# One adaLN-attention-FFN layer on eight cores: layer products of 32 columns, the mixing package on ScalarE's queue, another blend, and tile 1's values behind tile 0's scores

## The chip, the cores and the metric

The kernel runs as one program on the 8 cores of one Trainium2 chip. Each core computes 8 of the 64 samples by itself; no core waits for another. The metric is the device time of the slowest core in microseconds (us). Three timed executions of the kernel before gave 59.18, 59.08 and 59.08 us, median 59.08.

## The reference

For each of 64 samples (32 channels by 512 positions) a small network turns a 128-element condition into eight mixing weights, and these blend eight 32 by 32 channel-mixing matrices. The mixed activations go through an attention with a latent key/value projection, then a grouped convolution with a feed-forward layer and a gated low-rank part.

```python
h   = gelu(cond @ W0 + b0); h = gelu(h @ W1 + b1)      # [64,128], two layers
att = softmax(h @ W2 + b2)                             # eight weights per sample
mixed = einsum('boi,bih->boh', einsum('bk,koi->boi', att, weight), x) + (att @ bias_k)[:, :, None]
q = rope(mixed @ Wq); lat = mixed @ Wc; k = rope(lat @ Wk); v = lat @ Wv
x = x + softmax(q @ k.T / 4) @ v @ Wo                  # 32 heads of 16
y = conv1d(x, weight, groups=4) + cond @ c_weight.T + fside_S_0
x = x + y @ W.T + b + sum_e 2 * softmax(y @ Wr.T)[e] * (y @ A[e].T @ Bm[e].T)
```

## The kernel before

A core holds its 8 samples as two tiles t = 0, 1 of 4 samples; 4 samples times 32 channels fill the 128 partitions. The program is written by hand: each engine has its own list of instructions in a fixed order, and semaphores (`wait_ge`, `then_inc`) tie the lists together. Nothing is scheduled automatically, so the order around the change is what is written: lines 514 to 578 for TensorE (PE), 737 to 794 for VectorE (DVE), 877 to 949 for ScalarE (ACT), 970 to 992 for GpSimd (POOL), and 239 to 263 for SyncE (SP), which issues nearly all loads.

The stages that the change touches, in order of time:

- **Loads.** SP issues `first`, `mixing`, `x_tok`, `latent_w`, the first half of `wq`, `tables`, the second half of `wq`, and then the late weights (lines 239 to 249). ACT issues only `condition` (line 877). The `mixing` package holds the eight kernels, the bias rows, the 0/1 mask `own_batch`, the context weights and the `quarter` masks.
- **The condition network** (`condition_mlp`, lines 271 to 289). PE first runs six filler matmuls (`keep_clock`, line 269), then the product of the first layer (L277), written 16 times side by side to fill 128 columns although 8 columns are read. Between the layers stand the bias products of the logits (L273) and two short fillers of 256 columns. ACT applies Gelu to the product (L882, L885), then loads the table for Exp (L888).
- **The blend** (lines 591 to 614). For each tile DVE multiplies the eight kernels by the eight unnormalized weights (L596), sums over the eight (L601), takes a reciprocal (L605) and lays the result into a block-diagonal `mix_blk` (L610). The product has 34 groups of eight: 32 kernels, one of ones (the sum of the weights) and one that picks a row's own weight for the bias. POOL scales the bias with it (`bias_blk`, L958), and PE multiplies it by a constant (L313).
- **Projections.** PE mixes the channels (L303), forms the latent (L322), keys (L355, L356) and queries (L328 for tile 0; L337, L342, L347 for tile 1, in high and low parts). DVE applies the rotary embedding with the cosines and sines of `tables`. PE turns keys and queries (L387, L378, L379), ACT copies them out (`k_blk` L827, `q_t` L832) and copies the values (`value_copy`, L816), which SP then spreads over `val_blk` by eight small DMAs (L257).
- **Scores.** PE forms the scores of a tile (L400) when its `q_t`, its four `k_blk` and its values' copy are ready. DVE subtracts the maximum (L660, L664), ACT exponentiates (L837), PE turns the result (L411) and multiplies by the values (L424).

Of the kernel before, what the change touches and what calls it, by code (L numbers as in the profile page):

```python
# [8 lines left out]
BATCH, C, F = 64, 32, 512  # L9
# [27 lines left out]
BLENDED = {"kernels": C, "sum": 1, "own_weight": 1}  # L37
MIXING = {"mix": (C + 2) * KMIX, "bias_rows": C, "own_batch": NB, "cw_t": C, "side": C, "quarter": HH}
# [18 lines left out]
def build(nc, first, condition, mixing, x_tok, latent_w, wq, tables, wo, late, wf, wlora, out):  # L57
# [10 lines left out]
    with ctx:  # L68
# [45 lines left out]
        mix_max, mix_inv = sb("mix_max", [P, T]), sb("mix_inv", [P, T])  # L114
        blended_cols, blended = columns(BLENDED)
        mix_prod, mix_all, mix_blk = sb("mix_prod", [P, T, blended, KMIX]), sb("mix_all", [P, T, blended]), sb("mix_blk", [P, T, NB, C])
        bias_own, bias_blk = sb("bias_own", [P, NB, C]), sb("bias_blk", [P, T, NB, C])
        mix_bias = sb("mix_bias", [P, T, P])
# [84 lines left out]
        mix_prod_ready, mix_all_ready, mix_ready = sem("mix_prod_ready"), sem("mix_all_ready"), sem("mix_ready")  # L203
        bias_own_ready, bias_blk_ready = sem("bias_own_ready"), sem("bias_blk_ready")
# [60 lines left out]
        def _(pe):  # L265
# [5 lines left out]
            def condition_mlp():  # L271
# [8 lines left out]
                keep_clock(bank(0, A), 1, F // 2)  # L280
# [300 lines left out]
        def _(dve):  # L581
# [9 lines left out]
            weights_of = mixing_part("mix").rearrange("p (o k) -> p o k", k=KMIX)  # L591

            def blend(t):

                dve.wait_ge(weight_ready, t + 1)
                dve.tensor_tensor(mix_prod[:, t, :, :], weight[:, t, :].unsqueeze(1).to_broadcast([P, blended, KMIX]),  # L596
                                  weights_of, ALU.mult).then_inc(mix_prod_ready, 1)
# [5 lines left out]
            def mix_reciprocal(t):  # L603
                dve.wait_ge(mix_all_ready, t + 1)
                dve.reciprocal(mix_inv[:, t:t + 1], mix_all[:, t, blended_cols["sum"]]).then_inc(mix_inv_ready, 1)  # L605

            def mix_blocks(t):

                dve.wait_ge(mix_inv_ready, t + 1)
                dve.scalar_tensor_tensor(mix_blk[:, t, :, :],  # L610
                                         mix_all[:, t, blended_cols["kernels"]].unsqueeze(1).to_broadcast([P, NB, C]),
                                         mix_inv[:, t:t + 1],
                                         mixing_part("own_batch").unsqueeze(2).to_broadcast([P, NB, C]),
                                         ALU.mult, ALU.mult).then_inc(mix_ready, 1)
# [182 lines left out]
        def _(act):  # L797
# [79 lines left out]
            act.dma_start(condition_sb[:, :], condition).then_inc(condition_in, 16)  # L877
            act.wait_ge(ones_set, 1)
# [36 lines left out]
            value_copy(1)  # L915
            query_copy(0)
            key_blocks(1, range(3, HH))
            wo_high(0)
            wo_high(1)
            wo_high(2)  # L920
# [31 lines left out]
        def _(pool):  # L952
            def bias_blocks(t):

                if t == 0:
                    pool.wait_ge(bias_own_ready, 1)
# [137 lines left out]
```

## Time and profile before

| | before |
|---|---|
| median of 3 timed executions | 59.08 us (59.08 to 59.18) |
| the profiled execution's own time | 58.96 us |
| its span, slowest core | 57.1 us (8 cores: 56.9 to 57.1) |
| PE busy / DVE busy / ACT busy / POOL busy, slowest core | 50.7 / 31.7 / 29.4 / 25.1 us |
| longest item of the chain that ended last | DMA of `tables_sb`, 21% of the span |
| PE in the chain | 53% of the span |

The span runs from the first to the last instruction of a core in one profiled execution; the device time also holds what lies before and after it, here 58.96 - 57.1 = 1.9 us. Busy time of an engine is the union of its instructions; a busy PE may still be waiting inside its pipeline, and weight loads are listed apart (PEld). A bracket such as `[0.20 <-DVE k_rot L650]` says how long the engine stood idle before the row, and who released it.

### The profile page before, as it was taken

The numbers are of one execution on the slowest core, as the hardware profiler recorded it, in microseconds if no ns is written. First come the engines' busy times: TensorE is split into PE (matmuls) and PEld (weight loads), VectorE is DVE, ScalarE is ACT, GpSimd is POOL, SyncE is SP. The second block draws the span as 40 slices with busy tenths as digits, with TensorE's granted clock in tenths as the row PEclk, the third lists the DMA queues.
The fourth block names the chain that finished last, engine by engine and source line by source line (L and its number), as shares of the span: only waits on it lengthen the run. The fifth ranks groups of instructions, "written<-read, shape, count | busy, mean of one in ns | idle before, by whom it ended". The sixth has DMA issues, their size and how long they took to land.

```text
span 57.1 us, 1533 instructions; the slowest of 8 cores (56.9 to 57.1 us)
## 1 busy us (share of the span) xinstructions
PE 50.7 (89%) x640; PEld 38.8 (68%) x640; DVE 31.7 (55%) x71; ACT 29.4 (51%) x64; POOL 25.1 (44%) x25
## 2 busy tenths in 40 slices
PE   4999858999989999974989799999999999999910
PEld 1366617988346676663866566786798999999900
DVE  2000389785599590299699531858286332447530
ACT  1812910354979996995975890095502404243100
POOL 6900706999299991069980009019960000000000
PEclk9999999999999999999999999999999999999998
DMA  0784999899999996153000000000000000000252
GB/s 0 165 86 176 327 241 207 183 309 414 417 378 329 304 237 103 58 124 92 6 0 11 0 0 0 0 6 11 6 0 0 0 11 0 0 0 0 98 177 93
DMA packets 3431, 6.53 MB, mean 114 GB/s; under 512 B 382, under 2 KB 2430, under 8 KB 3168
## 3 DMA queue, kind: packets, MB, share of 16 engines
q1 hardware_dynamic: 2992, 6.10, 37.0%
q10 hardware_dynamic: 432, 0.33, 1.8%
q8 instruction: 5, 0.08, 0.7%
q14 instruction: 2, 0.02, 0.1%
HBM read 5.35 MB, written 0.52 MB: 103 GB/s over the span
## 4 chain that ended last, share of the span: by engine, by line
PE 53%; DMA 21%; DVE 11%; SPq 4%; ACT 3%; issue 3%
DMA tables_sb<-in_tables 21%; PE ps L473 10%; PE ps L450 4%; PE ps L439 4%; PE ps L445 4%; PE ps L489 4%; PE ps L483 4%; PE ps L494 4%; PE ps L328 3%; PE ps L387 3%; DVE prob L664 2%; DVE s_max L660 2%; PE ps L400 2%; PE ps L347 2%; PE ps L342 2%
## 5 line engine op out<-in xcount | busy, mean ns | idle before, releaser
L963 POOL TENSOR_TENSOR wf_lo<-wf_raw,wf_hi 128x548 fp32r<-128x548 f32 x4 | 5.4, 1356 | 7.2 <-ACT wf_hi L893 7.2
L967 POOL TENSOR_TENSOR wo_lo<-wo_raw,wo_hi 128x512 fp32r<-128x512 f32 x4 | 5.0, 1284 | 3.2 <-ACT wo_hi L897 3.2
L473 PE MATMUL ps<-late_sb,x_ph 128*128 128x128 f32 x48 | 5.8, 277 | 0.0
L473 PEld LDWEIGHTS ps<-late_sb,x_ph 128*128 128x128 f32 x48 | 5.6, 192 | 0.3 <-issue 0.2
L963 POOL TENSOR_TENSOR wq_lo<-wq_sb,wq_hi 128x512 fp32r<-128x512 f32 x4 | 5.0, 1278 | 1.2 <-ACT wq_hi L893 1.2
L269 PE MATMUL ps<-const-bfloat16-1.0 128*128 128x512 bf16 (+1 forms) x12 | 4.5, 503 | 0.8 <-PEq L1086 0.8
L827 ACT ACTIVATE k_blk<-ps,mixing_sb 128x512 f32<-128x512 f32 x8 | 4.9, 699 | 0.0
L328 PE MATMUL ps<-wq_sb,hid 128*128 128x512 f32 x8 | 3.8, 592 | 0.0
L982 POOL MEMSET val_blk<- 128x4352 f32 x1 | 3.7, 3721 | 0.0
L303 PE MATMUL ps<-mix_blk,x_in 128*128 128x128 f32 x16 | 2.5, 287 | 0.8 <-DVE mix_blk L610 0.8
L642 DVE TENSOR_TENSOR q_rot<-ps,tables_sb 128x512 f32<-128x512 f32 x2 | 1.4, 692 | 3.0 <-PE ps L347 2.4
L303 PEld LDWEIGHTS ps<-mix_blk,x_in 128*128 128x128 f32 x16 | 2.1, 191 | 1.3 <-DVE mix_blk L610 1.3
L660 DVE TENSOR_REDUCE s_max<-ps 128x16 f32<-128x512 f32 x4 | 2.7, 683 | 0.4 <-PE ps L400 0.4
L702 DVE TENSOR_TENSOR conv_lo<-ps,conv_hi 128x512 fp32r<-128x512 f32 x2 | 1.4, 691 | 2.9 <-ACT conv_hi L856 2.9
L400 PE MATMUL ps<-k_blk,q_t 64*32 64x128 f32 x128 | 2.3, 273 | 0.7 <-issue 0.7
L269 PEld LDWEIGHTS ps<-const-bfloat16-1.0 128*128 128x128 bf16 x12 | 1.4, 124 | 2.2 <-issue 1.9
L489 PE MATMUL ps<-wf_lo,conv_hi 128*128 128x292 f32 (+1 forms) x16 | 2.9, 302 | 0.0
L664 DVE TENSOR_TENSOR prob<-ps,s_max 128x512 f32<-128x512 f32 x4 | 2.8, 691 | 0.1
L411 PE MATMUL ps<-tables_sb,prob 128*128 128x128 f32 x16 | 2.4, 283 | 0.5 <-ACT prob L837 0.5
L837 ACT ACTIVATE prob<-prob 128x512 f32<-128x512 f32 x4 | 2.5, 626 | 0.6 <-DVE prob L664 0.6
L856 ACT ACTIVATE conv_hi<-ps 128x512 fp32r<-128x512 f32 x2 | 1.2, 598 | 3.1 <-PE ps L473 3.1
L483 PE MATMUL ps<-wf_hi,conv_hi 128*128 128x292 f32 (+1 forms) x16 | 2.8, 295 | 0.0
(122 smaller groups left out, 119.8 us busy)
## 6 DMA issues: line engine op xcount, KB each, us to landing
wf_raw<-in_wf SPq DMA_DIRECT2D x1, 1096.0 KB, 17.3
wq_sb<-in_wq SPq DMA_DIRECT2D x2, 512.0 KB, 11.5
wo_raw<-in_wo SPq DMA_DIRECT2D x1, 1024.0 KB, 13.7
val_blk<-val SPq DMA_DIRECT2D x8, 68.0 KB, 3.9
x_in<-in_x_tok SPq DMA_DIRECT2D x1, 512.0 KB, 6.7
latent_sb<-in_latent_w SPq DMA_DIRECT2D x1, 512.0 KB, 8.2
tables_sb<-in_tables SPq DMA_DIRECT2D x1, 336.0 KB, 11.9
out<-q_rot SPq DMA_DIRECT2D x2, 128.0 KB, 1.8
```

What stands on the lines that cost most here:

```text
L269: pe.matmul(acc[:, 0:width], busy[:, 0:P], busy[:, 0:width], start=True, stop=True)
L303: mm = pe.matmul(ps_hid(t)[:, q * P:(q + 1) * P], x_in[:, t, q * M:(q + 1) * M], mix_blk[:, t, :, :].rearrange("r b o -> r (b o)"), start= ...
L328: mm = pe.matmul(ps_q(0), hid[:, 0, q, :], wq_sb[:, q, :], start=(q == 0), stop=(q == NP - 1))
L473: mm = pe.matmul(ps_y(t)[:, b * P:(b + 1) * P], x1_ph[:, t, b, d:d + M], wconv[:, d, :], start=False, stop=(d == 2), skip_group_check=True)
L483: pe.matmul(ps_outer(t, n), conv_hi[:, t, q, :], wf_hi[:, q, outer_columns(n)], start=(q == 0), stop=False)
L489: pe.matmul(ps_outer(t, n), conv_hi[:, t, q, :], wf_lo[:, q, outer_columns(n)], start=False, stop=False)
L660: dve.tensor_reduce(s_max[:, t, own(half)], score_rows(t, half), AX.X, ALU.max).then_inc(s_max_ready, 1)
L664: dve.tensor_tensor(prob[:, t, own(half), :], score_rows(t, half), s_max[:, t, own(half)].unsqueeze(2).to_broadcast([P, SLOTS, C]), ALU.su ...
L827: act.activation(k_blk[:, t, e, :, :].rearrange("p c n -> p (c n)"), ps_tk(t), ACT.Copy, scale=mixing_part("quarter")[:, e:e + 1]).then_in ...
L963: pool.tensor_tensor(lo[:, n, :], raw[:, n, :], hi[:, n, :].bitcast(f32), ALU.subtract).then_inc(lo_ready, 1)
L967: pool.tensor_tensor(wo_lo[:, c, :], wo_raw[:, c, :], wo_hi[:, c, :].bitcast(f32), ALU.subtract)\
L982: pool.memset(val_blk[:, :, :, :, :], 0.0).then_inc(blocks_cleared, 1)
```

## The change

It has five parts.

1. The products of the two layers are written over 32 columns instead of 128, and the filler matmul of 256 columns between the first layer's bias product and the second layer goes.
2. The `mixing` package is issued by ACT, behind `condition`, instead of by SP ahead of `x_tok`. It is 368 instead of 376 columns wide.
3. The blend has 32 groups instead of 34. The sum of the weights comes from ScalarE's accumulator beside the exponential; one reciprocal serves both tiles; a mask of 8 elements is multiplied by it (`own_inverse`); `mix_blk` is a product of two tensors. The own weight is picked by POOL (`pick_own`, 16 columns, once both tiles' weights are there) and summed by DVE (`own_weight`), and both `bias_blk` wait for that.
4. PE's list: `values(1)` stands behind `scores(0)` instead of ahead of the turn of tile 0's queries.
5. ACT's list: `value_copy(1)` stands behind the third `wo_high` instead of ahead of `query_copy(0)`; `wo_high(0)` stands ahead of `query_copy(0)`.

DVE at the blend. Before, `mix_prod`, `mix_all`, `mix_inv`, `mix_blk` are product, sum, reciprocal and block-diagonal weights of one tile:

```order
L588 TENSOR_REDUCE mix_max<-ps 128x1 x2
L596 TENSOR_TENSOR mix_prod<-weight,mixing_sb 128x272
L601 TENSOR_REDUCE mix_all<-mix_prod 128x34
L605 RECIPROCAL mix_inv<-mix_all 128x1
L610 SCALAR_TENSOR_TENSOR mix_blk<-mix_all,mix_inv,mixing_sb 128x128
```

And now, at the same place:

```order
L587 TENSOR_REDUCE mix_max<-ps 128x1 x2
L599 TENSOR_TENSOR mix_prod<-weight,mixing_sb 128x256
L592 RECIPROCAL mix_inv<-mix_sum 128x2
L604 TENSOR_REDUCE mix_all<-mix_prod 128x32
L608 TENSOR_TENSOR own_inv<-mixing_sb,mix_inv 128x8
L620 TENSOR_REDUCE picked<-pick_prod 128x2
L615 TENSOR_TENSOR mix_blk<-mix_all,own_inv 128x128
```

Tile 0 has six instructions instead of four, one of which waits for POOL; tile 1 has three instead of four.

PE around tile 1's queries. Before, L369 is `values(1)`, L387 the turn of tile 0's queries, L347 the last part of tile 1's queries, L400 a tile's scores:

```order
L342 MATMUL ps<-wq_lo,conv_hi 128x512 x4
L369 MATMUL ps<-tables_sb,lat 32x128 x16
L387 MATMUL ps<-tables_sb,q_rot 128x128 x4
L347 MATMUL ps<-wq_hi,conv_lo 128x512 x4
L400 MATMUL ps<-k_blk,q_t 32x128 x32
L378 MATMUL ps<-tables_sb,q_rot 128x128
```

Now, with line numbers one lower:

```order
L341 MATMUL ps<-wq_lo,conv_hi 128x512 x4
L386 MATMUL ps<-tables_sb,q_rot 128x128 x4
L346 MATMUL ps<-wq_hi,conv_lo 128x512 x4
L399 MATMUL ps<-k_blk,q_t 32x128 x32
L368 MATMUL ps<-tables_sb,lat 32x128 x16
L377 MATMUL ps<-tables_sb,q_rot 128x128
```

The 32 products of `values(1)` moved behind the last part of tile 1's queries and tile 0's scores, and still stand ahead of the turn of tile 1's queries (L378, now L377).

ACT at the same time. Before, `val` is `value_copy(1)`, `q_t` a `query_copy`:

```order
L827 ACTIVATE k_blk<-ps,mixing_sb 128x512 x7
L816 ACTIVATE val<-ps 128x16x16 x2
L832 ACTIVATE q_t<-ps 128x512
L827 ACTIVATE k_blk<-ps,mixing_sb 128x512
L897 ACTIVATE wo_hi<-wo_raw 128x512 x3
L832 ACTIVATE q_t<-ps 128x512
```

Now:

```order
L837 ACTIVATE k_blk<-ps,mixing_sb 128x512 x7
L909 ACTIVATE wo_hi<-wo_raw 128x512
L842 ACTIVATE q_t<-ps 128x512
L837 ACTIVATE k_blk<-ps,mixing_sb 128x512
L909 ACTIVATE wo_hi<-wo_raw 128x512 x2
L826 ACTIVATE val<-ps 128x16x16 x2
L842 ACTIVATE q_t<-ps 128x512
```

One `wo_high` went ahead of tile 0's `query_copy`, and the copy of tile 1's values went behind the third `wo_high`, just ahead of tile 1's `query_copy`.

```diff
-MIXING = {"mix": (C + 2) * KMIX, "bias_rows": C, "own_batch": NB, "cw_t": C, "side": C, "quarter": HH}
+MIXING = {"mix": C * KMIX, "bias_rows": C, "pick": KMIX, "own_batch": NB, "cw_t": C, "side": C, "quarter": HH}
...
-        PAD = P // B
+        PAD = C // B
-        ps_mid1, ps_mid2 = bank(T - 1, A)[:, 0:P], bank(T - 1, BB)[:, 0:P]
+        ps_mid1, ps_mid2 = bank(T - 1, A)[:, 0:PAD * B], bank(T - 1, BB)[:, 0:PAD * B]
...
-            sp.dma_start(mixing_sb[:, :], mixing).then_inc(mixing_in, 16)
             sp.dma_start(x_in[:, :, :], x_tok).then_inc(x_loaded, 16)
...
                 second_bias(0)
-                keep_clock(bank(0, A), 1, F // 2)
                 pe.wait_ge(condition_in, 16)
...
-            values(1)
             turn(0, q_roped, q_rot, ps_tq(0), q_turned)
             queries_low()
             scores(0)
+            values(1)
             turn_sum(1, q_parts, q_rot, q_sin, ps_tq(1), q_turned)
...
+            def mix_reciprocal():
+                dve.wait_ge(weight_ready, T)
+                dve.reciprocal(mix_inv[:, :], mix_sum[:, :]).then_inc(mix_inv_ready, 1)
...
+            def own_inverse():
+                dve.wait_ge(mix_inv_ready, 1)
+                dve.tensor_tensor(own_inv[:, :, :], mixing_part("own_batch").unsqueeze(1).to_broadcast([P, T, NB]),
+                                  mix_inv[:, :].unsqueeze(2).to_broadcast([P, T, NB]), ALU.mult).then_inc(own_inv_ready, 1)
...
+            def own_weight():
+                dve.wait_ge(pick_prod_ready, 1)
+                dve.tensor_reduce(picked[:, :], pick_prod[:, :, :], AX.X, ALU.add).then_inc(picked_ready, 1)
...
-            for t in range(T):
-                blend(t)
-                blend_sum(t)
-                mix_reciprocal(t)
-                mix_blocks(t)
+            blend(0)
+            mix_reciprocal()
+            blend_sum(0)
+            own_inverse()
+            own_weight()
+            mix_blocks(0)
+            blend(1)
+            blend_sum(1)
+            mix_blocks(1)
...
             act.dma_start(condition_sb[:, :], condition).then_inc(condition_in, 16)
+            act.dma_start(mixing_sb[:, :], mixing).then_inc(mixing_in, 16)
...
-                act.activation(weight[:, t, :], ps_logit(t), ACT.Exp, bias=mix_max[:, t:t + 1]).then_inc(weight_ready, 1)
+                act.activation(weight[:, t, :], ps_logit(t), ACT.Exp, bias=mix_max[:, t:t + 1],
+                               accum_out=mix_sum[:, t:t + 1]).then_inc(weight_ready, 1)
...
+            def pick_own():
+                pool.wait_ge(weight_ready, T)
+                pool.tensor_tensor(pick_prod[:, :, :], weight[:, :, :], mixing_part("pick").unsqueeze(1).to_broadcast([P, T, KMIX]),
+                                   ALU.mult).then_inc(pick_prod_ready, 1)
```

## Rows read from the trace of the kernel before

**Rows 1.** Spans and TensorE clock of two cores.
```profile
core 0: 57.1 us, clock 0.997
core 6: 57.1 us, clock 1.000
```

**Rows 2.** Chain of waits, core 0: start us, length us, what.
```profile
3.07 11.89 DMA tables_sb<-in_tables
...
21.79 0.60 PE ps L369 x32
...
22.97 0.94 PE ps L347 x4
...
24.63 0.61 DVE q_sin L645
...
27.11 1.18 PE ps L400 x63
```

**Rows 3.** Timeline of PE, core 0: start, length, instructions [idle before].
```profile
0.78 2.72 PE L269 MATMUL ps<-const-bfloat16-1.0 128*128 128x512 bf16 x6 [0.78 <-PEq L1086]
3.29 0.63 PE L277 MATMUL ps<-first_sb 128*128 128x128 f32 x2
3.72 0.63 PE L273 MATMUL ps<-first_sb,ones 128*128 128x128 f32 x2
...
5.95 0.71 PE L288 MATMUL ps<-condition_sb,mid_rows 128*128 128x128 f32 x4 [0.17 <-DVE mid_rows L584]
...
6.95 1.03 PE L269 MATMUL ps<-const-bfloat16-1.0 128*128 128x512 bf16 x4
8.81 0.71 PE L303 MATMUL ps<-mix_blk,x_in 128*128 128x128 f32 x4 [0.82 <-DVE mix_blk L610]
9.49 0.46 PE L313 MATMUL ps<-bias_blk,even_share 128*128 128x128 f32 x2
...
17.15 0.63 PE L387 MATMUL ps<-tables_sb,k_rot 128*128 128x128 f32 x4 [0.20 <-DVE k_rot L650]
...
25.28 0.33 PE L378 MATMUL ps<-tables_sb,q_rot 128*128 128x128 f32 x1 [0.29 <-DVE q_sin L645]
```

**Rows 4.** Timeline of ACT, core 0.
```profile
5.58 1.28 ACT L888 ACT_TABLE_LOAD   x1
6.88 0.42 ACT L888 ACTIVATE weight<-ps,mix_max 128x8 f32<-128x8 f32 x2
...
17.81 4.16 ACT L827 ACTIVATE k_blk<-ps,mixing_sb 128x512 f32<-128x512 f32 x7
22.50 0.66 ACT L816 ACTIVATE val<-ps 128x256 f32<-128x256 f32 x2 [0.53 <-PE ps L369]
...
26.41 0.60 ACT L832 ACTIVATE q_t<-ps 128x512 f32<-128x512 f32 x1 [0.64 <-PE ps L379]
```

**Rows 5.** Timeline of DVE, core 0.
```profile
7.25 0.44 DVE L596 TENSOR_TENSOR mix_prod<-weight,mixing_sb 128x272 f32<-128x272 f32 x1 [0.39 <-ACT weight L888]
...
8.40 0.35 DVE L610 SCALAR_TENSOR_TENSOR mix_blk<-mix_all,mix_inv,mixing_sb 128x128 f32<-128x128 f32 x1
8.67 0.43 DVE L596 TENSOR_TENSOR mix_prod<-weight,mixing_sb 128x272 f32<-128x272 f32 x1
```

**Rows 6.** Timeline of POOL, core 0.
```profile
5.66 0.71 POOL L976 TENSOR_TENSOR ctx_prod<-first_sb,mixing_sb 128x256 f32<-128x256 f32 x1 [2.76 <-DMA mixing_sb<-in_mixing]
6.33 0.39 POOL L978 TENSOR_TENSOR bias_own<-mixing_sb 128x128 f32<-128x128 f32 x1
8.55 0.79 POOL L958 TENSOR_SCALAR bias_blk<-bias_own,mix_all,mix_inv 128x128 f32<-128x128 f32 x1 [1.83 <-DVE mix_inv L605]
```

**Rows 7.** Line 865, core 0: reading ScalarE's accumulator, ns min/median/max.
```profile
L865 ACT ACTIVATION_READ_ACCUMULATOR g_exp<-ps,g_max x2: 192/192/192, 49.5 to 51.2; 128x1 f32 x2
```

**Rows 8.** Line 257, core 0, 22 to 27 us: tile 1's spreading DMAs.
```profile
L257 SPq DMA_DIRECT2D val_blk<-val x4: 585/602/602, 23.2 to 25.1; - x4
DMA to landing us min/median/max: 2.1/2.4/3.9
```

More of the change, by code:

```diff
@@ L113, in build @@
         weight = sb("weight", [P, T, KMIX])
-        mix_max, mix_inv = sb("mix_max", [P, T]), sb("mix_inv", [P, T])
-        blended_cols, blended = columns(BLENDED)
-        mix_prod, mix_all, mix_blk = sb("mix_prod", [P, T, blended, KMIX]), sb("mix_all", [P, T, blended]), sb("mix_blk", [P, T, NB, C])
+        mix_max, mix_sum, mix_inv = sb("mix_max", [P, T]), sb("mix_sum", [P, T]), sb("mix_inv", [P, T])
+        mix_prod, mix_all, mix_blk = sb("mix_prod", [P, T, C, KMIX]), sb("mix_all", [P, T, C]), sb("mix_blk", [P, T, NB, C])
+        own_inv = sb("own_inv", [P, T, NB])
         bias_own, bias_blk = sb("bias_own", [P, NB, C]), sb("bias_blk", [P, T, NB, C])
+        pick_prod, picked = sb("pick_prod", [P, T, KMIX]), sb("picked", [P, T])
         mix_bias = sb("mix_bias", [P, T, P])
@@ L601, in blend_sum, with mix_blocks @@
                 dve.tensor_reduce(mix_all[:, t, :], mix_prod[:, t, :, :], AX.X, ALU.add).then_inc(mix_all_ready, 1)
-            def mix_reciprocal(t):
-                dve.wait_ge(mix_all_ready, t + 1)
[L605 to L614, printed above, removed]
+            def own_inverse():
+                dve.wait_ge(mix_inv_ready, 1)
+                dve.tensor_tensor(own_inv[:, :, :], mixing_part("own_batch").unsqueeze(1).to_broadcast([P, T, NB]),
+                                  mix_inv[:, :].unsqueeze(2).to_broadcast([P, T, NB]), ALU.mult).then_inc(own_inv_ready, 1)
+            def mix_blocks(t):
+                dve.wait_ge(own_inv_ready, 1)
+                dve.wait_ge(mix_all_ready, t + 1)
+                dve.tensor_tensor(mix_blk[:, t, :, :], mix_all[:, t, :].unsqueeze(1).to_broadcast([P, NB, C]),
+                                  own_inv[:, t, :].unsqueeze(2).to_broadcast([P, NB, C]), ALU.mult).then_inc(mix_ready, 1)
+            def own_weight():
+                dve.wait_ge(pick_prod_ready, 1)
+                dve.tensor_reduce(picked[:, :], pick_prod[:, :, :], AX.X, ALU.add).then_inc(picked_ready, 1)
             def context_bias():
@@ L914, in _ @@
             key_blocks(1, range(0, 3))
-            value_copy(1)
+            wo_high(0)
             query_copy(0)
             key_blocks(1, range(3, HH))
-            wo_high(0)
             wo_high(1)
             wo_high(2)
+            value_copy(1)
             query_copy(1)
@@ L952, in _ @@
         def _(pool):
+            def pick_own():
+                pool.wait_ge(weight_ready, T)
+                pool.tensor_tensor(pick_prod[:, :, :], weight[:, :, :], mixing_part("pick").unsqueeze(1).to_broadcast([P, T, KMIX]),
+                                   ALU.mult).then_inc(pick_prod_ready, 1)
             def bias_blocks(t):
[L955 to L959 removed]
+                pool.wait_ge(bias_own_ready, 1)
+                pool.wait_ge(picked_ready, 1)
+                pool.wait_ge(mix_inv_ready, 1)
+                pool.tensor_scalar(bias_blk[:, t, :, :], bias_own[:, :, :], picked[:, t:t + 1], mix_inv[:, t:t + 1],
+                                   ALU.mult, ALU.mult).then_inc(bias_blk_ready, 1)
             def weight_low(raw, hi, lo, hi_ready, lo_ready, n):
@@ L1034, in constants @@
         "quarter": (row[:, None] // D % HH == np.arange(HH)[None, :]).astype(f),
+        "pick": (row[:, None] % C // SHARE == np.arange(KMIX)[None, :]).astype(f),
         "own_batch": (row[:, None] // C == np.arange(NB)[None, :]).astype(f),
@@ L1044 @@
     kernels = np.tile(a["L0_cond_weight"][..., 0].transpose(2, 1, 0).reshape(C, C * KMIX), (NB, 1))
-    ones, rows = np.ones((P, KMIX), np.float32), np.arange(P)
-    own_weight = (rows[:, None] % C // SHARE == np.arange(KMIX)[None, :]).astype(np.float32)
     biases = np.tile(np.repeat(a["L0_cond_bias_k"], SHARE, axis=0), (NB, 1))
```

14 lines of the change are left out of this document (6 added, 8 removed).

## Prediction, written before the changed kernel ran

> **What bounds the kernel now.** I read the spans of the cores first, then the chain of waits, then the timelines of the engines at each edit. The spans differ by 0.2 us at most and two cores end last [rows 1], so what counts is a core that is late, not a typical one. In the slowest, core 0, the chain of waits starts in a DMA: `tables_sb` was issued at 3.07 us and landed 11.89 us later, at 14.96 [rows 2]. From there the chain goes through the rotary embedding on VectorE to TensorE, which had stood idle 0.20 us for the turned keys at 17.15 [rows 3]. So ahead of 17.15 core 0 has 0.20 us of slack on TensorE: work saved there ahead of the keys' turn buys nothing in this core unless the tables come earlier as well. Behind it TensorE runs without a gap up to the last part of tile 1's queries (22.97 to 23.92, rows 2), VectorE takes over with two instructions to 25.24, and TensorE continues at 25.28 [rows 2, 3]. This second stretch is on the path in every core.
>
> The clock needs care. The six fillers of 512 columns from 0.78 last 2.72 us together, the four at 6.95 last 1.03 [rows 3]: about 0.43 and 0.21 us apart, that is 1.2 GHz first and 2.4 GHz later, although the mean granted clock reads 0.997 [rows 1]. Ahead of the rise TensorE had been busy nearly all the time since 0.78.
>
> **Layer products.** A product in float32 runs as two passes. L277 starts at 3.29 and the next product at 3.72 [rows 3], so a pass of 128 columns takes 0.21 us; one of 32 columns would take 0.05. The activation waits for both, so a layer gains 0.16 us if the weight loads pace the second pass, and 0.32 if they don't. I take 0.2 for each of the two layers, near the lower end since the load of a second pass has little left to hide under: 0.4 together, bounds 0.3 to 0.65. The removed filler was not waited for. Everything behind the second layer moves with it: the table load for Exp starts when Gelu ends and takes 1.28, and the exponential follows at 6.88 [rows 4].
>
> **Blend.** Before, the four instructions of tile 0 run from 7.25 to 8.75 [rows 5]: 1.50 us. Now there are six. By their sizes the 256-column product and sum cost 0.42 each (0.44 for 272), the reciprocal, the 8-element mask and the own weight some 0.17 to 0.2 each, the block product 0.30 to 0.35: 1.7 to 1.8 us in a row. But only two of them need the instruction just ahead of them, and an independent one starts 0.08 before its predecessor ends (8.67 against 8.75, rows 5), with no wait of 0.03 between; four such joints leave some 1.4. The accumulator's reading adds 0.19 [rows 7] to the second exponential, whose result is needed only 0.4 us later, by the reciprocal. POOL's pick of 16 columns starts at about the same time; `bias_own` of 128 columns takes 0.39 and `ctx_prod` of 256 0.71 [rows 6], so 0.2 to 0.35 for it, done just when VectorE wants it. Yet TensorE's bias product (L313) waits for `bias_blk`, which ended at 9.34 [rows 6], 2.09 after the blend's start; now it starts behind the own weight at about 1.15 to 1.25 and again takes 0.79, so ends at 1.95 to 2.05. The blend is worth 0.05 us of TensorE's time, bounds -0.3 to +0.2. The front as a whole: 0.45 us.
>
> **Mixing on ScalarE's queue.** The package landed 4.3 us after its issue at 1.2 in core 0; POOL waited for it until 5.66 [rows 6]. ScalarE issues it at the same moment, as its second DMA, and starts its first table load 0.45 later, which a wait of over a microsecond ahead of the first Gelu covers. SyncE issues `x_tok` and all that follows 0.47 us earlier (one issue of 0.42 and its gap). If the transfers follow their issue, the tables land 0.47 earlier; if bandwidth sets it, the same bytes stand ahead of them and they land as before; if the package's packets mixed among the others cost time, later. I take 0.15 earlier, bounds -0.2 to +0.5, nearer to the bandwidth case because the tables took 11.89 us to land where a small transfer on a quiet system takes 2.1 to 3.9 [rows 2, 8]: they stood in a line of data, not of issues. The Trainium skill, "DMA: Bandwidth & Descriptors", section "Issuing engines are not separate DMA queues", says that transfers from several engines interleave on the same 16 DMA engines and only issue time is saved; by it this term would be near 0.
>
> **Values behind scores.** TensorE's 0.60 us of `values(1)` (21.79, rows 2) leave the stretch ahead of tile 1's queries. The queries' last part then ends at 23.3 instead of 23.92, VectorE's two instructions end at 24.63 instead of 25.24. TensorE runs `scores(0)` from 23.3 (its 64 instructions take some 1.1 us, as at 27.11, rows 2), then `values(1)`, and reaches the turn at 23.3 + 1.08 + 0.6 = 24.97 instead of 25.28. So TensorE's own work is now the later of the two: 0.3 of the 0.6 is gained. On ScalarE the seven `k_blk` end at 21.97, `wo_high(0)` ends at about 22.5, and tile 0's `q_t` follows the turn that now ends at 22.4, ready at 23.1, just ahead of 23.3. The copy of tile 1's values waits for TensorE to about 25.1 and takes 0.66 [rows 4]; tile 1's `q_t` is wanted at 26.41 - 0.3 = 26.1, so it is free by then. `scores(1)` starts at 26.8 instead of 27.11 and all behind it moves by 0.3. VectorE's work on tile 0's scores starts at 24.6 and has a wait ahead of tile 1's. SyncE spreads tile 1's values from 25.8 instead of 23.2: four issues of 0.6, the last at 27.7, landing 2.1 to 3.9 later [rows 8], by 31.6; they are used at about 32.7. The bounds of this part: 0 (if ScalarE's order delays one `q_t` by as much) and 0.6.
>
> **Sum, core 0, against its own time of 58.96** (span 57.1 and 1.86 around it): front 0.45, of which nothing counts by itself; tables 0.15, which count because TensorE would then arrive 0.65 ahead of the keys; values 0.3. 58.96 - 0.45 = 58.51. The median of the timed executions lies 0.12 above the profiled one, so 58.63, rounded 58.65. Cores whose tables come early gain 0.75 and don't decide. The forecast's own range is 58.25 to 58.95: the upper end with tables unchanged and values at half, the lower with tables 0.5 earlier and the front fully used.
>
> **Rivals.**
> (a) The clock rises later, and the kernel gets slower. The change takes four times 0.16 us of column work and a filler of 0.21 us out of the 2.7 us between 3.29 and 5.95, in a stretch where TensorE had been busy without a break before the rise. In core 0 the rise lies before the fillers at 6.95, with little to spare. If it does not come there, the logits, the context product and the four fillers run at 1.2 GHz: from 5.7 they take 0.85 (four passes of 128 columns at 0.21), 0.85 (two of 256) and 1.7 (four fillers at 0.43) and end at 9.1 instead of 8.0, past the blend, and the mixing starts at 9.1 instead of 8.81 [rows 3]; 0.5 to 0.9 us more at half speed cost another 0.25 to 0.4. TensorE is 0.6 late, 0.2 of it hidden by the tables in core 0, and 0.3 comes back from the values: 59.08 + 0.1 to 0.4, I say 59.3. It decides as soon as one core of eight is hit. For it: the change thins out just this stretch. Against it: weight loads keep the engine occupied through the same stretch, and six fillers ahead are untouched. The Trainium skill, "TensorE: Matmul & The Clock Gate", section "The HAM clock gate", states that the default is the throttled clock and that activity releases it; less activity speaks for this rival.
> (b) The tables come no earlier, or a little later, and ScalarE's new order costs `scores(0)` some 0.1 to 0.2. What is left is 0.1 of the values' 0.3: 58.98, no change. For it: the 11.89 us [rows 2]. Against: there is 0.3 to lose in two independent places.
> (c) The mixing package lands past 6.1 us, sharing its way with `x_tok`. Then context product, own bias and pick (0.71, 0.39, 0.3) end after VectorE wants the pick at 7.75, and the front's 0.45 turns into nothing; core 0 hides that behind the tables. Time 58.75 to 58.95.
>
> **Chances.** The forecast 0.5; (a) 0.22; (b) 0.14; (c) 0.08; 0.06 for something else of either sign. Faster means over 0.2% (58.96 or less), slower 59.20 or more; 0.2% is about what a measurement of this kernel tells from no change. Faster: 0.5, most of (c), a little else: 0.6. Same: (b), and part of (a): 0.18. Slower: 0.22. The range that should hold the time 8 times in 10 reaches to (a) and stops short of the lowest end: 58.3 to 59.4.
>
> **What would show it.** The first Gelu 0.2 and the second 0.4 earlier in cores whose `first` lands alike; fillers behind the context product still 0.21 apart in all eight cores (else (a)); `mix_blk` of tile 0 some 1.4 us behind the blend's start; landing of the tables near 14.8 in the latest core and TensorE idle ahead of L386 there; the turn of tile 1's queries starting right behind `values(1)` without a wait for `q_sin`; `scores(1)` starting 3.5 us behind the end of tile 1's query parts instead of 3.2, that is 0.3 later by that measure and 0.3 earlier by the keys' turn. The prediction is wrong if the slowest core's chain does not start in the tables, if the clock's rise moves, or if a wait for `val_blk` appears ahead of L423.

## The result: 3.5 us slower, and the profile after

| | before | after |
|---|---|---|
| median of the timed executions | 59.08 us (58.97 to 59.18, 4) | 62.59 us (61.74 to 62.65, 4) |
| profiled execution's own time | 58.96 us | 62.59 us |
| spans of the eight cores | 56.9 to 57.1 us | 58.7 to 60.8 us |
| busy, slowest core: PE / DVE / ACT / POOL | 50.7 / 31.7 / 29.4 / 25.1 us | 53.0 / 31.5 / 29.7 / 25.2 us |
| longest item of the chain that ended last | DMA `tables_sb`, 21% | DMA `mixing_sb`, 13% |

The ratio is 1.054, with a 95% interval of 1.0445 to 1.0635. The forecast was 58.65 us with a range of 58.3 to 59.4: wrong in sign and size. An execution more than 1.5% above the fastest of its kernel counts as slow and is left out of ratios and intervals, while medians are of all executions; the profiled ones of the third, seventh and tenth kernel below (60.72, 61.76 and 59.24 us) are such.

I read the spans first (core, span, mean granted clock), of the kernel after:

```profile
core 0: 60.5 us, clock 1.000
...
core 4: 60.8 us, clock 1.000
...
core 6: 58.9 us, clock 1.000
core 7: 60.5 us, clock 0.944
```

Before, the cores lay within 0.2 us [rows 1]; now within 2.1, and all are late. The beginning of the chain of waits of core 4, the slowest (start us, us, what):

```profile
0.74 0.40 ACTq L887
...
1.18 7.81 DMA mixing_sb<-in_mixing
...
9.13 0.79 POOL ctx_prod L994
...
9.96 1.22 PE ps L294 x2
11.19 1.71 PE ps L269 x4
12.89 0.85 PE ps L302 x4
```

The tables are gone from the chain. In their place stands the mixing package, landed 7.81 us after its issue, at 8.99; over the cores it lands at 7.3 to 9.0, where it came at 3.6 to 5.5 before. Two kinds of row matter behind it: who waits, and how long TensorE's rows last. First POOL and DVE in core 4, by their timelines (start us, us, engine, line, operation, idle before and releaser):

```profile
9.13 0.78 POOL L994 TENSOR_TENSOR ctx_prod<-first_sb,mixing_sb 128x256 f32<-128x256 f32 x1 [6.24 <-DMA mixing_sb<-in_mixing]
...
10.23 0.21 POOL L968 TENSOR_TENSOR pick_prod<-weight,mixing_sb 128x16 f32<-128x16 f32 x1
```

```profile
9.01 0.42 DVE L599 TENSOR_TENSOR mix_prod<-weight,mixing_sb 128x256 f32<-128x256 f32 x1 [1.21 <-DMA mixing_sb<-in_mixing]
...
10.48 0.17 DVE L620 TENSOR_REDUCE picked<-pick_prod 128x2 f32<-128x16 f32 x1 [0.51 <-POOL pick_prod L968]
10.56 0.28 DVE L615 TENSOR_TENSOR mix_blk<-mix_all,own_inv 128x128 f32<-128x128 f32 x1
```

`mix_blk` of tile 0 ends at 10.84, against 8.75 before [rows 5]. Now TensorE, the same core:

```profile
3.88 0.63 PE L277 MATMUL ps<-first_sb 128*128 128x32 f32 x2 [0.38 <-DMA first_sb<-in_first]
...
6.38 1.22 PE L287 MATMUL ps<-condition_sb,mid_rows 128*128 128x128 f32 x4
9.96 1.22 PE L294 MATMUL ps<-ctx_prod,ones 128*128 128x256 f32 x2 [2.36 <-POOL ctx_prod L994]
10.98 1.91 PE L269 MATMUL ps<-const-bfloat16-1.0 128*128 128x512 bf16 x4
12.69 1.06 PE L302 MATMUL ps<-mix_blk,x_in 128*128 128x128 f32 x4
...
15.89 1.39 PE L321 MATMUL ps<-hid,latent_sb 128*128 128x128 f32 x9
```

And the two starts in the same core before:

```profile
8.81 0.71 PE L303 MATMUL ps<-mix_blk,x_in 128*128 128x128 f32 x4 [0.74 <-DVE mix_blk L610]
...
11.43 1.84 PE L322 MATMUL ps<-hid,latent_sb 128*128 128x128 f32 x13
```

In the kernel after TensorE stands idle for 2.36 us, and then the four fillers take 1.91 us, 0.43 apart, where before they took 1.03 [rows 3]: the clock is still at 1.2 GHz at 11 us. The mixing has no releaser in its row. `mix_blk` has been ready since 10.84, but TensorE comes to it only at 12.69. By the durations of its rows every core but core 7 stays at the lower level from the start, and the records of the granted clock put the rise at 11.7 to 14.7 us; core 7 had risen at 4.5 and fell again at 8.0, in the wait.

The loss of core 4 adds up from these rows. The latent product stands at 15.89, against 11.43 in the same core before: 4.46 later. At 2.4 GHz the context product and fillers would take 1.30 (0.45 from 6.50 to 6.95 in [rows 3], and four times 0.21), so the mixing would start at 11.26 instead of 8.81: **2.45 from the late package alone**. It starts at 12.69: 1.43 from the lower clock. From its start to the latent product it takes 3.20 instead of 2.62: 0.58 more. So **2.0 from the clock**. The values give 0.57 back (below): 3.9, the difference of the spans (60.8 - 56.9).

### The profile page after: what moved, and what is told of

Read it like the earlier page. It is cut to its first block, busy times and chain, and to the rows that moved or that the text cites. A ratio compares the mean times of both kernels' runs of the same rounds, so it can differ in the third digit from the quotient of the medians.

```text
span 60.8 us, 1538 instructions; the slowest of 8 cores (58.7 to 60.8 us)
## 1 busy us (share of the span) xinstructions
PE 53.0 (87%) x639; PEld 40.7 (67%) x639; DVE 31.5 (52%) x72; ACT 29.7 (49%) x66; POOL 25.2 (41%) x26
## 4 chain that ended last, share of the span: by engine, by line
PE 70%; DMA 13%; DVE 5%; ACT 3%; issue 2%; POOL 1%; ACTq 1%; POOLq 0%
DMA mixing_sb<-in_mixing 13%; PE ps L472 9%; PE ps L327 6%; PE ps L302 4%; PE ps L399 4%; PE ps L449 4%; PE ps L438 3%; PE ps L444 3%; PE ps L493 3%; PE ps L482 3%; PE ps L488 3%; PE ps L321 3%; PE ps L269 3%; PE ps L386 3%; DVE prob L670 2%; DVE s_max L666 2%
## 5 line engine op out<-in xcount | busy, mean ns | idle before, releaser
L269 PE MATMUL ps<-const-bfloat16-1.0 128*128 128x512 bf16 (+1 forms) x11 | 5.1, 610 | 0.8 <-PEq L1104 0.8
L810 ACT ACTIVATE mix_bias<-ps 128x128 f32<-128x128 f32 x2 | 0.6, 278 | 7.2 <-PE ps L312 7.2
L994 POOL TENSOR_TENSOR ctx_prod<-first_sb,mixing_sb 128x256 f32<-128x256 f32 x1 | 0.8, 779 | 6.2 <-DMA mixing_sb<-in_mixing 6.2
L302 PEld LDWEIGHTS ps<-mix_blk,x_in 128*128 128x128 f32 x16 | 3.1, 266 | 0.4 <-DVE mix_blk L615 0.3
L294 PE MATMUL ps<-ctx_prod,ones 128*128 128x256 f32 x2 | 1.2, 715 | 2.4 <-POOL ctx_prod L994 2.4
L302 PE MATMUL ps<-mix_blk,x_in 128*128 128x128 f32 x16 | 3.1, 342 | 0.0
L630 DVE TENSOR_TENSOR hid<-ps,mix_bias 128x512 f32<-128x512 f32 x2 | 1.4, 692 | 3.1 <-PE ps L302 3.0
L410 PE MATMUL ps<-tables_sb,prob 128*128 128x128 f32 x16 | 2.4, 283 | 0.5 <-ACT prob L847 0.5
## 6 DMA issues: line engine op xcount, KB each, us to landing
tables_sb<-in_tables SPq DMA_DIRECT2D x1, 336.0 KB, 12.1
```

Source lines behind the costliest of these rows:

```text
L269: pe.matmul(acc[:, 0:width], busy[:, 0:P], busy[:, 0:width], start=True, stop=True)
L302: mm = pe.matmul(ps_hid(t)[:, q * P:(q + 1) * P], x_in[:, t, q * M:(q + 1) * M], mix_blk[:, t, :, :].rearrange("r b o -> r (b o)"), start= ...
```

## Experiments

There were twelve runs of ten kernels (the last two repeat the ninth and the first), each beside the kernel before on the same chip. Its medians there were 59.3 to 59.5 with more scatter than above, so I go by the ratios. Two executions each carry the ratios of the second and the eighth kernel, four those of the sixth and the tenth, 6 to 12 the others; the seventh has none.

The theory at this point: one edit, the package on ScalarE's queue, is the whole loss, half through the wait and half through the clock. Rival: the thin layer products keep the clock low by themselves.

**1. The package back on SyncE's queue, all else as after.**

```diff
+            sp.dma_start(mixing_sb[:, :], mixing).then_inc(mixing_in, 16)
             sp.dma_start(x_in[:, :, :], x_tok).then_inc(x_loaded, 16)
...
-            act.dma_start(mixing_sb[:, :], mixing).then_inc(mixing_in, 16)
```

> The changed kernel with one part undone: SyncE issues the mixing package ahead of x_tok again; layer products of 32 columns, the new blend and the moved values stay. In the changed kernel the package landed 7.3 to 9.0 us after the span's start (3.9 to 5.4 before), POOL's context product and TensorE's context matmul waited for it, and TensorE ran at 1.2 GHz up to 11.7 to 14.8 us. Theory A (the package's lateness is the cause of all of it, the slow clock included): the package lands by 5.5 us, the four fillers behind the context product are 0.21 us apart, and the time is what was forecast for the rest, 58.5 to 58.8. Theory B (the thinner layer products hold the clock down by themselves): the package lands early, but the fillers are 0.43 us apart in some cores and the time is 59.1 to 59.6.

Measured 58.74 us, ratio 0.990 (0.986 to 0.995). The whole loss goes with one line moved back, and the other parts together are a gain of 1%. In four of eight cores, though, the clock rises late. Core 0, TensorE's timeline:

```profile
6.64 1.06 PE L295 MATMUL ps<-ctx_prod,ones 128*128 128x256 f32 x2
7.49 1.85 PE L270 MATMUL ps<-const-bfloat16-1.0 128*128 128x512 bf16 x4
9.18 0.61 PE L303 MATMUL ps<-mix_blk,x_in 128*128 128x128 f32 x4
```

1.85 instead of 1.03 for four fillers, and the mixing starts at 9.05 to 9.50 in such cores, against 8.13 to 8.73 in the others. That is the forecast's rival (a), true in half of the cores and worth less than the values bring.

**2. Only the package moved, all else as before.**

```diff
-            sp.dma_start(mixing_sb[:, :], mixing).then_inc(mixing_in, 16)
...
+            act.dma_start(mixing_sb[:, :], mixing).then_inc(mixing_in, 16)
```

> The kernel before with one part of the change: ScalarE issues the mixing package behind condition. Theory A: the package lands 7 to 9 us after the start, and the time is that of the changed kernel plus the 0.57 us that the moved values gave there: 62.5 to 63.3, with the clock late too, since TensorE idles 1 to 3 us ahead of the context matmul. Theory B: the wait costs its 2 to 2.5 us, but with layer products of 128 columns the clock has risen by 6.5 us and stays up: 61.0 to 61.6.

63.28 us, ratio 1.063 (1.051 to 1.076). With 128-column products the clock does rise, at 4.5 to 6.6 us, and in seven cores it falls again in the wait. Core 6, TensorE:

```profile
5.87 0.71 PE L287 MATMUL ps<-condition_sb,mid_rows 128*128 128x128 f32 x4 [0.41 <-DVE mid_rows L583]
9.41 1.22 PE L294 MATMUL ps<-ctx_prod,ones 128*128 128x256 f32 x2 [2.83 <-POOL ctx_prod L976]
10.42 1.91 PE L268 MATMUL ps<-const-bfloat16-1.0 128*128 128x512 bf16 x4
```

0.71 for four passes ahead of the wait (2.4 GHz), 1.22 for the context product behind it (0.60 before). So the thin products are not needed for this loss.

Two cores of this kernel show the price of the clock by itself. Both wait 1.56 us for POOL ahead of the context product, core 2 up to 8.22 and core 7 up to 8.44. In core 2 the clock falls at 8.8, in core 7 it stays up. The four fillers, core 2 and then core 7:

```profile
8.76 1.84 PE L268 MATMUL ps<-const-bfloat16-1.0 128*128 128x512 bf16 x4
```

```profile
8.98 1.03 PE L268 MATMUL ps<-const-bfloat16-1.0 128*128 128x512 bf16 x4
```

From the context product to the latent product core 2 takes 5.29 us (8.22 to 13.51), core 7 3.64 (8.44 to 12.08): 1.65 us by the clock after equal waits. Their spans are 58.9 and 57.5 us.

**3. Only the layer products thin, and the filler gone.**

```diff
-        PAD = P // B
+        PAD = C // B
...
-                keep_clock(bank(0, A), 1, F // 2)
```

> The kernel before with one part of the change: layer products of 32 columns, and the filler between the layers gone. Theory A: the exponential comes 0.3 to 0.4 us earlier, the slowest core is bound by its tables, 58.8 to 59.1. Theory B: in the cores whose clock rose last before (6.2 to 6.5 us) it rises one step later, behind the fillers; the mixing starts 0.3 to 0.6 us late there: 59.2 to 59.6.

59.15 us, ratio 0.999 (0.996 to 1.003): nothing. Core 4 and core 1, TensorE:

```profile
5.32 0.71 PE L287 MATMUL ps<-condition_sb,mid_rows 128*128 128x128 f32 x4 [0.34 <-DVE mid_rows L583]
5.87 0.60 PE L294 MATMUL ps<-ctx_prod,ones 128*128 128x256 f32 x2
6.30 1.03 PE L269 MATMUL ps<-const-bfloat16-1.0 128*128 128x512 bf16 x4
8.18 0.71 PE L302 MATMUL ps<-mix_blk,x_in 128*128 128x128 f32 x4 [0.85 <-DVE mix_blk L609]
```

```profile
5.63 1.23 PE L287 MATMUL ps<-condition_sb,mid_rows 128*128 128x128 f32 x4
6.64 1.06 PE L294 MATMUL ps<-ctx_prod,ones 128*128 128x256 f32 x2
7.50 1.91 PE L269 MATMUL ps<-const-bfloat16-1.0 128*128 128x512 bf16 x4
9.21 0.99 PE L302 MATMUL ps<-mix_blk,x_in 128*128 128x128 f32 x4
```

The same edit gives 0.63 us at the mixing in core 4 (8.18, where the same core had 8.81), while core 1 starts at 9.21, 0.24 later than core 1 before (8.97), since its fillers ran at 1.2 GHz. Four cores of eight are of the second kind, and the slowest core decides. In core 5, whose clock is up early, TensorE waits 0.99 us for `x_tok`, the last to come, up to 8.93. The same happens in 8 of the 40 cores with thin products and an early package (0.84 to 1.32 us, starts at 8.32 to 8.93), so there the landing of `x_tok` takes part of what the front gains.

**4. Only tile 1's values moved.** TensorE's and ScalarE's lists as in parts 4 and 5 of the change.

```diff
-            values(1)
             turn(0, q_roped, q_rot, ps_tq(0), q_turned)
             queries_low()
             scores(0)
+            values(1)
```

> The kernel before with one part of the change: tile 1's values behind tile 0's scores, with ScalarE's list that goes with it. In the changed kernel the stretch from the end of the high and rest parts of tile 1's queries to the first turn of tile 1's query parts took 2.92 us in core 4 against 3.49 in core 0 before, 0.57 less, where 0.3 was forecast. Theory: the same here, 58.45 to 58.6. Rival (the forecast's own sum): 0.3 less, 58.75 to 58.85.

58.62 us, ratio 0.988 (0.982 to 0.994), the one part that is worth something alone. From L342 to the turn of tile 1's queries it takes 4.02 us in cores 0 and 4, before 4.59: 0.57, as the theory said.

**5. Only the blend**, with the package at its place.

> The kernel before with one part of the change: the new blend alone, mixing package on SyncE, layer products of 128 columns, values in their old place. With its inputs there in time the new blend ran, where the package was early, as forecast: six instructions overlapping. Theory: worth 0.05 to 0.2 us on TensorE ahead of the keys, hidden where the tables are late: ratio 0.996 to 1.001 against before. Rival (POOL's pick holds up the block product, as it did in the changed kernel where VectorE stood idle 0.51 us for it): mix_blk of tile 0 comes 0.2 to 0.5 us later than before, ratio 1.003 to 1.008.

59.32 us, ratio 0.997 (0.992 to 1.001): not told from no change. Its four instructions of before took 1.50 us [rows 5], its six now 1.27 (7.42 to 8.69 in core 4); TensorE takes up the mixing at 8.70 to 9.06, before at 8.68 to 9.12. The rival's 0.2 to 0.5 of delay is not there.

**6. Why does the package land late? x_tok waits for it.** Theory I: both transfers are served in turn, so the small one ends with the large one. Theory II: something in the queue of ScalarE, whatever runs beside it.

```diff
+            sp.wait_ge(mixing_in, 16)
             sp.dma_start(x_in[:, :, :], x_tok).then_inc(x_loaded, 16)
```

> The changed kernel with one wait added: SyncE issues x_tok only when the mixing package has landed; the package stays on ScalarE's queue. 
On ScalarE's queue with x_tok held back the package lands 2.4 to 4.3 us after its issue. The issues of core 4, first here, then in the kernel after (the last number is us to landing):

```profile
x_in<-in_x_tok SPq DMA_DIRECT2D x1, 512.0 KB, 3.5
mixing_sb<-in_mixing ACTq DMA_DIRECT2D x1, 184.0 KB, 2.5
```

```profile
x_in<-in_x_tok SPq DMA_DIRECT2D x1, 512.0 KB, 7.3
mixing_sb<-in_mixing ACTq DMA_DIRECT2D x1, 184.0 KB, 7.8
```

The queue isn't slow; sharing is. The records of single packets say how. In the kernel after the package's 128 packets of 1472 bytes run from 3.04 to 8.26 us in core 4, among packets of 4096 bytes (x_tok's 128, then those of the loads behind it); from 4.5 to 7.0 us 100 small and 105 large ones start. Before, the package's ran nearly alone, from 2.39 to 3.66. The Trainium skill, "DMA: Bandwidth & Descriptors", section "Queues, rings and completion order", says that each engine takes turns between the queues it has work for, packet by packet; by that rule 128 small packets end when nearly 128 large ones have gone. These records agree nearly: when the 128th large packet starts, at 6.90 us, 105 small ones have started.

A second thing adds to it in core 4. From 4.05 to 4.58 us no packet over 100 bytes starts, and in the 0.9 us from 3.6 to 4.5 only two. Such a pause stands in every core before (0.7 to 1.7 us, between 3.1 and 5.3) and in seven of eight after (0.5 to 0.8 us, between 3.9 and 5.2). In core 4 before, all 128 packets of the package had started ahead of it; after, ten had. What makes the pause isn't shown.

The time was 61.08 us (60.82 to 61.39), ratio 1.027 (1.021 to 1.034), above what I expected. The wait has moved to x_tok in three cores; core 0, the slowest:

```profile
6.64 1.06 PE L295 MATMUL ps<-ctx_prod,ones 128*128 128x256 f32 x2
7.49 1.59 PE L270 MATMUL ps<-const-bfloat16-1.0 128*128 128x512 bf16 x4
10.93 0.68 PE L303 MATMUL ps<-mix_blk,x_in 128*128 128x128 f32 x4 [1.85 <-DMA x_in<-in_x_tok]
```

Its clock had risen at 8.6 and fell again at 12.0, behind that wait, so this core pays for the wait and for the clock.

**7. How much is the clock? Six fillers in the wait**, ahead of the context product, in the kernel after.

> The changed kernel with six filler matmuls of 512 columns ahead of the context matmul, where TensorE stood idle 1.2 to 3.0 us. The package lands as late as in the changed kernel. Theory (part of the loss is the clock: of the 4.4 us by which the latent product came later in the slowest core, I count 2.45 for the package and 2.0 for TensorE at 1.2 GHz up to 14.7 us): the clock rises earlier, at the latest near 11.5 us, and the time falls by 0.7 to 1.5 us to 61.1 to 61.9. Rival (the idle time did not matter to the clock, and the fillers only stand in the way): 62.5 to 63.

Four executions took 59.96, 61.14, 61.60 and 61.76 us, median 61.37, with the package landing as late as before this edit. That is below the 62.59 of the kernel after, but with 1.8 us of scatter, and the kernel before took 59.5 here instead of 59.1, so the size of the gain, 1.2 by the medians, is rough and no ratio is given. The rows are surer. Core 4, TensorE:

```profile
6.64 2.77 PE L269 MATMUL ps<-const-bfloat16-1.0 128*128 128x512 bf16 x6
9.21 0.96 PE L294 MATMUL ps<-ctx_prod,ones 128*128 128x256 f32 x2
10.00 1.03 PE L269 MATMUL ps<-const-bfloat16-1.0 128*128 128x512 bf16 x4
10.87 0.60 PE L302 MATMUL ps<-mix_blk,x_in 128*128 128x128 f32 x4
```

The six fillers of core 4 still stand 0.43 apart; the clock rises in the context product behind them (9.9 by its record), and the mixing starts at 10.87 instead of 12.69. Two cores rise there, three during the six fillers, and three had risen ahead of them; in the kernel after seven rose only at 11.7 to 14.7. But fillers are no guarantee. Core 5 runs its six at 2.4 GHz (1.47 us), then waits 1.96 us for POOL, its clock falls at 10.7, and it ends last, with a span of 60.0 us against 57.2 to 58.4 in the others. What stays is the package.

**8. The two transfers exchanged**: package on SyncE's queue, x_tok on ScalarE's.

```diff
-            sp.dma_start(x_in[:, :, :], x_tok).then_inc(x_loaded, 16)
+            sp.dma_start(mixing_sb[:, :], mixing).then_inc(mixing_in, 16)
...
-            act.dma_start(mixing_sb[:, :], mixing).then_inc(mixing_in, 16)
+            act.dma_start(x_in[:, :, :], x_tok).then_inc(x_loaded, 16)
```

> The changed kernel with the two packages swapped: SyncE issues the mixing package as its second DMA, as before the change, and ScalarE issues x_tok behind condition. Theory I (turns by packet between the two queues): the package is late again, landing at 6.5 to 9 us although it is on SyncE's queue, and the time is that of the changed kernel, 61.5 to 63. Theory II (ScalarE's queue is the slow one): the package lands by 5.5 us, x_tok later than 9 us.

61.90 us, ratio 1.043 (1.034 to 1.051). The package is late on SyncE's queue too. Core 6, the issues and POOL:

```profile
mixing_sb<-in_mixing SPq DMA_DIRECT2D x1, 184.0 KB, 7.2
```

```profile
8.47 0.78 POOL L994 TENSOR_TENSOR ctx_prod<-first_sb,mixing_sb 128x256 f32<-128x256 f32 x1 [5.58 <-DMA mixing_sb<-in_mixing]
```

With x_tok on another queue it lands 5.7 to 7.2 us after its issue; with x_tok behind it in its own queue (experiment 1) 2.7 to 4.8. What counts is that the package stands ahead of x_tok in one queue, not which engine issues it.

**9 and 10. Which parts are worth keeping?** Both have the package on SyncE's queue, the blend and the values. The ninth has thin products with the fillers between them restored and the second one longer; the tenth has products of 128 columns.

```diff
                 second_bias(0)
+                keep_clock(bank(0, A), 1, F // 2)
...
-                keep_clock(bank(0, A), 1, F // 2)
+                keep_clock(bank(0, A), 1)
```

> The changed kernel with the mixing package back on SyncE's queue ahead of x_tok, and with the cover of TensorE between the two layer products put back: a filler of 256 columns where the 32-column product leaves a gap, the second filler 512 columns instead of 256. 32-column layer products, new blend and values behind scores stay. Theory (the package's landing cost the 3.5 us, the thin layers leave the clock's rise late in some cores when nothing covers them, the values give 0.57): no core's fillers behind the context product at 0.43 apart, each L303 start before 9.0, the values' 0.57 in every core: ratio 0.985 to 0.992, 58.2 to 58.6 beside a kernel before of 59.1, and nothing slower than the run with the package alone put back (0.990). Rival 1 (it is the 32-column products themselves, with or without fillers, that leave the rise late): two to four cores again at 8.7 us or later with fillers at 0.43, ratio as in that run, 0.990. Rival 2 (the 512-column filler now stands in the way of a second layer that is ready): front 0.1 to 0.2 later in the cores with an early package, ratio 0.99 to 0.995.

> The kernel before with the new blend and the values behind the scores; layer products of 128 columns with the filler between them, the mixing package on SyncE's queue. Theory: blend worth 0 to 0.2 (alone it measured 0.997, not told from no change), values 0.57 (alone 0.988): 58.35 to 58.6 beside 59.1, ratio 0.984 to 0.991; the clock rises as in the kernel before, in every core before 7 us. Rival (the gains don't add, since the blend's gain lies ahead of the keys' turn and is hidden behind the tables in the cores that decide): 0.988 as the values alone. If the layer products matter at all in the sum, the kernel with them thin and covered, in the same call, is 0.2 or more faster than this one; if they don't, the two are equal within 0.15 us.

58.49 us, ratio 0.986 (0.981 to 0.991), and 58.70, ratio 0.986 (0.979 to 0.992). Two cores of each rose late (5 and 7; 2 and 3), more than the theory allowed. In the tenth kernel these two cores had also waited 0.81 and 0.57 us for `first` ahead of the first product. The thin products add nothing that can be told.

**11 and 12. Do the fillers help?** The ninth kernel and the first again, on one chip.

> The same text as the kernel with the mixing package on SyncE's queue and the fillers between the layer products kept, now beside the one without these fillers, on one chip. Theory (32-column products without cover let the clock rise late): at most two of eight cores have their four fillers behind the context product more than 1.2 us long together, and the time is 0.1 to 0.4 below that of the kernel beside it. Rival (which cores rise late is chance of the execution and the landing of the first package, the cover has no part in it): as many late cores in both, times equal within 0.1.

> The changed kernel with only the mixing package back on SyncE's queue, beside the one that also keeps the fillers. Theory: three to five late cores (four in the first profile of it), 58.6 to 58.9 beside 58.4 to 58.6. Rival: no difference between the two, in late cores or in time.

58.65 us (ratio 0.990, 0.986 to 0.994) with the fillers, 58.70 (0.9925, 0.989 to 0.996) without, and three late cores in each (context product 1.06 us long instead of 0.60). The rival held: the restored fillers do nothing that shows in the time or in the number of late cores. In the records of the granted clock they do show. Without them no core with thin products rises between 4.6 and 8.4 us, all are earlier or later (23 cores with a record); with them 7 of 16 cores rise between 4.9 and 6.6. Over all profiles with an early package, one each: with 128-column products 3 cores of 32 rose late (0, 1, 0 and 2 of 8, in before and three experiments), with 32-column products 16 of 40 (4, 4, 3 without the fillers, 2 and 3 with them). Leaving out the profiles of the third and the tenth kernel it is 1 of 24 and 12 of 32. So the thin products make a late rise more common. Why one core of a run is hit and another not, I can't say.

## Why the prediction was wrong, point by point

**Mixing on ScalarE's queue: the step that failed.** The term priced the tables alone (0.15 earlier, bounds -0.2 to +0.5). The package itself had no term, although it is the first thing that POOL and DVE wait for. Rival (c) named the mechanism, "sharing its way with `x_tok`", and put its threshold at 6.1 us (by its own terms 7.75 - 1.40 = 6.35, a slip that changes nothing here), but gave it 0.08 and a price of 58.75 to 58.95. Two errors made the price small. It lost only the front's gain and hid that behind the tables, but the package came 1.2 to 2.9 us past 6.1, and TensorE had only 0.20 of slack in core 0 [rows 3]. And it was kept apart from rival (a), though a TensorE that waits is just what goes with a clock that stays down or falls: 2.0 us in core 4. Measured, the term is 2.45 us of wait and 2.0 of clock in core 4 after, and alone the move costs 6.3% (experiment 2), where 0.15 was to be gained. I had the row for it: the package was the only load behind the first two to stand ahead of x_tok's 512 KB in one queue, and landed 4.3 us after its issue with that order. The question "what if it no longer stands ahead?" was put to the tables, behind it, and not to the package. The tables came no earlier either, at 14.7 us in core 4 (2.59 + 12.1) against 14.0 (3.07 + 10.9). Two of the prediction's own signs of being wrong came: the slowest core's chain doesn't start in the tables, and the clock's rise moved.

**Clock, rival (a).** Mechanism right, and more than the 0.22 it was given: with the package early about two cores in five rise late with thin products. The price (mixing at 9.1, 0.1 to 0.4 in the end) was near: 8.8 to 9.5 measured. That one core of eight decides fits experiment 1, where the three longest spans (56.8, 56.8 and 57.0 us) are those of late cores; but a loss did not follow, since the values' gain is larger.

**Layers.** Forecast 0.4, bounds 0.3 to 0.65. From the first product to the exponential it took 3.59 us in core 0 [rows 3, 4]. In the third experiment it takes 2.96 in core 4, where the clock is up by the second layer: 0.63, the upper bound. In core 1 it takes 3.37, 0.22 gained, and in the kernel after 3.53 in core 4 (3.88 to 7.41): 0.06, below my bound, since the logits then run at 1.2 GHz. As a gain of the slowest core it measured nothing (ratio 0.999).

**Blend.** Forecast 1.4 us for tile 0 and 0.05 at TensorE. Alone it took 1.27. Counted from the start of the first exponential, TensorE takes up the mixing 1.80 us later in all eight cores (within 0.01), where it took 1.93 before: 0.13, inside the bounds and more than the 0.05. One step was missed: the accumulator's reading also follows the first exponential, so the blend starts 0.47 behind that exponential's start instead of 0.37. That costs 0.1 of the 0.23 that the shorter chain gives. In the kernel after it took 1.83, with 0.51 of waiting for POOL's pick, as rival (c) had said of a late package.

**Values behind scores.** Forecast 0.3 of 0.6; measured 0.57. Core 4 after, TensorE:

```profile
27.40 1.16 PE L399 MATMUL ps<-k_blk,q_t 64*32 64x128 f32 x64
28.30 0.70 PE L368 MATMUL ps<-tables_sb,lat 64*32 64x128 f32 x32
28.93 0.33 PE L377 MATMUL ps<-tables_sb,q_rot 128*128 128x128 f32 x1
...
30.75 1.15 PE L399 MATMUL ps<-k_blk,q_t 64*32 64x128 f32 x64 [0.73 <-issue]
31.83 1.09 PE L410 MATMUL ps<-tables_sb,prob 128*128 128x128 f32 x8
...
33.17 1.04 PE L423 MATMUL ps<-val_blk,prob_t 128*32 128x68 f32 x55 [0.25 <-ACT prob_t L851]
```

The direction and the limit were right: no wait for `q_sin` is left ahead of the turn, and none for `val_blk` at L423. The term was mis-sized. I put `scores(0)` and `values(1)` at 1.08 + 0.6 us; together they take 1.53 (27.40 to 28.93), 0.15 less. Values start 0.90 behind the scores' start, while L410 starts 1.08 behind that of tile 1's scores. Neither waits. What differs is the form of what follows: values have the 64*32 of the scores, L410 has 128*128. That this is the cause is my reading; no run tests it. I also had the queries end at 23.3 where the rows give 23.23 (scores at 23.83, less 0.60). These two make 0.22 of the 0.27 that the forecast was short.

**Sum.** With the package early, the parts make 58.5 to 58.7 us, which is the number I forecast, by another division: values 0.57 instead of 0.3, tables and layers nothing. That the number is the same is luck. It doesn't redeem the forecast, since the change moves the package.

## What to carry to other kernels

Before a load moves to another queue, list what it stood ahead of: it loses that place, and a package of small packets beside one of large packets ended here about when the large one did. Price an engine's wait with the clock, not only in waiting time, when TensorE is the engine that waits early in the kernel. And when a mean over cores looks better, look for the core that ends last: a gain of 0.6 in half of the cores was worth nothing here.

## What the runs showed of the hardware

- Two queues with work shared the DMA engines nearly packet by packet (100 small and 105 large ones in 2.5 us of core 4). A package of 184 KB in packets of 1472 bytes, issued together with 512 KB in packets of 4096 bytes, landed after 7.8 us in core 4, the large one after 7.3; with x_tok held back it took 2.5.
- The granted clock fell around waits of TensorE: in seven of eight cores of the second kernel, with idle stretches of 1.56 to 2.83 us; the eighth had waited 1.56 too and stayed up. In core 6 the stretch was 2.83 us (0.71 us for four passes ahead of it, 1.22 for two of double width behind it, where 0.60 is usual). The mean granted clock of a core can read 1.000 (core 4 after) although its rows show 1.2 GHz until past 12 us; durations of equal rows tell more. The Trainium skill, "TensorE: Matmul & The Clock Gate", section "The HAM clock gate", describes the rise with sustained activity; the rows of experiment 7, where with fillers in the wait every core is up by 10.0 us, agree.
- `first`, issued ahead of both by SyncE, also came later in some cores of the kernel after: TensorE started its product at 3.29 to 4.09 us, against 3.29 in seven cores before and 3.45 in the eighth. That the change does it isn't shown: in the tenth kernel, with the package on SyncE's queue, two cores started at 4.06 and 4.31.
